# A graph recommender kernel: three superblocks per graph layer, two gathered categories per degree superblock, and a rearranged setup

**Profile.** The page is one execution under the profiler, slowest core; times in us unless marked ns, Lnnn a source line. Parts: engine busy times, 40 slices in busy tenths (PEclk is TensorE's granted clock), DMA queues, the critical chain, the costliest instruction groups (busy, mean ns, idle before and its releaser), DMA issues.

```text
span 3682.1 us, 66259 instructions
## 1 busy us (share of the span) xinstructions
PE 3313.3 (90%) x16014; PEld 1660.6 (45%) x16014; DVE 3147.1 (85%) x7109; ACT 2541.1 (69%) x5447; POOL 2800.8 (76%) x2092
## 2 busy tenths in 40 slices
PE   1288888997999999999999999999999999999990
PEld 0145544443445454444444444444444444444440
DVE  3788899897878788999999999999999999999970
ACT  2134447775767677777877778778777787787770
POOL 1167888777878675888888888888888888888886
PEclk9988999998999999999999999999999999999995
DMA  3334432222222222222222222222222222222211
GB/s 113 106 100 107 109 96 67 48 59 48 52 65 51 61 42 65 52 59 48 56 57 48 59 53 51 59 49 55 58 47 58 54 51 59 50 55 59 47 30 12
DMA packets 117368, 222.42 MB, mean 60 GB/s; under 512 B 83800, under 2 KB 89864, under 8 KB 100865
## 3 DMA queue, kind: packets, MB, share of 16 engines
q1 hardware_dynamic: 46980, 200.59, 16.2%
q0 software_dynamic: 69680, 19.34, 8.3%
q10 hardware_dynamic: 580, 1.00, 0.1%
HBM read 205.56 MB, written 13.04 MB: 59 GB/s over the span
## 4 chain that ended last, share of the span: by engine, by line
POOL 61%; issue 16%; PE 14%; DVE 4%; DMA 3%; another core or an unknown queue 2%; ACT 0%; POOLq 0%; ACTq 0%; SPq 0%; DVEq 0%
POOL gs L564 35%; PE bank L858 7%; POOL sqj L564 6%; POOL gdst L564 6%; POOL yd_d L671 5%; POOL wide L564 4%; PE bank L787 3%; POOL keys L564 2%; DMA cxp_d<-wide 1%; POOL nodemem L564 1%; PE bank L838 1%; PE bank L802 1%; PE bank L832 1%; DVE wide L1542 1%
## 5 line engine op out<-in xcount | busy, mean ns | idle before, releaser
L858 PE MATMUL bank<-wide,T 125*128 125x500 f16 x11620 | 2668.4, 377 | 85.9 <-DVE wide L1542 76.2
L1542 DVE TENSOR_SCALAR wide<-wide 125x1000 f16<-125x1000 f16 x5270 | 2284.2, 476 | 196.4 <-PE bank L858 185.5
L858 PEld LDWEIGHTS bank<-wide,T 125*128 125x128 f16 x11620 | 1112.3, 99 | 1466.9 <-issue 171.2
L564 POOL DMA_INDIRECT gs<-out_d,slot_src x946 | 1306.3, 1381 | 282.9 <-issue 273.8
L1001 ACT ACTIVATE wide<-dist,one 125x1000 f16<-125x1000 f16 x540 | 606.8, 1124 | 65.4 <-PE bank L858 39.7
L992 ACT ACTIVATE dist<-wide 125x1000 f16<-125x1000 f16 x540 | 553.8, 1026 | 68.0 <-DVE wide L1486 65.3
L564 POOL DMA_INDIRECT wide<-T_d,slot_cate x272 | 364.7, 1341 | 180.0 <-issue 158.9
L938 ACT ACTIVATE wide<-bank,sc_i 64x500 f32<-64x500 f32 x250 | 165.3, 669 | 333.0 <-PE bank L858 333.0
L957 ACT ACTIVATE wide<-wide,b,g 128x500 f32<-128x500 f32 x250 | 200.6, 803 | 175.6 <-DVE wide L1499 171.3
L564 POOL DMA_INDIRECT sqj<-dis_d,listmem x160 | 238.2, 1489 | 67.0 <-issue 64.5
L838 PEld LDWEIGHTS bank<-wm,wide 128*125 128x125 f32 x2000 | 266.0, 196 | 36.7 <-ACT wide L957 3.6
(11 more groups left out here) (224 smaller groups left out, 2282.3 us busy)
## 6 DMA issues: line engine op xcount, KB each, us to landing
wide<-cate_d SPq DMA_DIRECT2D x125, 1220.7 KB
nodemem<-in_node SPq DMA_DIRECT2D x50, 312.5 KB
gs<-out_d,slot_src POOLq DMA_INDIRECT x946
wide<-cxp_d SPq DMA_DIRECT2D x750, 15.6 KB
cxp_d<-wide SPq DMA_DIRECT2D x3, 1953.1 KB
wide<-T_d,slot_cate POOLq DMA_INDIRECT x272
wide<-in_cont SPq DMA_DIRECT2D x1, 3906.2 KB
u_d<-nodemem POOLq DMA_DIRECT2D x3, 976.6 KB, 6.1
```

Of the source, the lines that this page charges most:

```text
L564: G.indirect_dma_start(out=out, out_offset=None, in_=table, in_offset=bass.IndirectOffsetOnAxis(index, 0)).then_inc(done, 16)
L858: ins = mm(psA[q][b][:, 0:BLK], lhsT=T16[:, j, c, :], rhs=onehot[kt % RING][:, b * BLK:(b + 1) * BLK], start=kt == 0, stop=kt == count - 1 ...
L1542: made = V.tensor_scalar(onehot[kt % RING], cate_b[q][:, c, :], float(P * jj), None, ALU.is_equal)
```

**Timings so far.**

| what | us |
|---|---|
| median of three runs | 3698.2 |
| the profiled execution's own time | 3683.9 |
| its span | 3682.1 |
| TensorE busy, matmuls (share) | 3313.3 (90%) |
| VectorE busy | 3147.1 (85%) |
| GpSimd busy | 2800.8 (76%) |
| ScalarE busy | 2541.1 (69%) |
| mean granted TensorE clock | 0.967 |

**Task.**

```python
deg = segment_sum(ones(E), dst, N)
dis = where(deg > 0, rsqrt(maximum(deg, 1.0)), 0.0)
norm = dis[src] * dis[dst]
x = node_emb; out = x / 4
for _ in range(3):
    x = segment_sum(x[src] * norm[:, None], dst, N)
    out = out + x / 4
ce = cate_table[cf] * (cf != 0)[..., None]
cate_emb = layer_norm(ce.reshape(E, 5 * D) @ Wc + bc, ln1_g, ln1_b)
cxn = (cx - mu) * rsqrt(var + EPS) * bn_g + bn_b      # over all edges
cont_emb = layer_norm(cxn @ Wq + bq, ln2_g, ln2_b)
seq = layer_norm(relu(concat(cate_emb, cont_emb)) @ Wm + bm, ln3_g, ln3_b)
y = (concat(out[src], out[dst], seq) @ Wf + bf).reshape(-1)
```

**Modification.** The plan: each degree superblock gathers two categories; each layer has three superblocks, the last of which closes the pass and takes the node steps; the 48 gathers of a layer are issued together in its first superblock, and its 48 tiles are spread by a table over the three. Over the whole plan the gathered category parts go from 44 to 29.

```diff
     for r in range(RS_DEG - 1):
-        plan += [(1, [dict(cats=(0, 1) if r % 2 else (0, 1, 2), graph=(0, r), project=r)])]
+        plan += [(1, [dict(cats=(0, 1), graph=(0, r), project=r)])]
...
-    plan += [(1, [dict(active=True)]), (1, [dict(cats=(0, 1))])]
+    plan += [(1, [dict(active=True)])]
     for n in range(1, LAYERS + 1):
-        for r, cats in enumerate((((2,) if n == 1 else ()), (), (0,))):
-            plan += [(1, [dict(cats=cats, graph=(n, r), **(dict(close=n) if r == RS2 - 1 else {}))])]
-        plan += [(1, [dict(cats=(1, 2), nodes=n)])]
-        if n < LAYERS:
-            plan += [(1, [dict(cats=(0,))])]
+        plan += [(1, [dict(cats=(0, 1) if n == 1 else (0,), graph=(n, 0))]), (1, [dict(graph=(n, 1))])]
+        plan += [(1, [dict(graph=(n, 2), nodes=n, close=n)])]
...
+def distances(graph):
+    return not graph or graph[0] == 0 or graph[1] != 1
...
+ACTIVE_TILES = ([(t, 34 + 2 * t) for t in range(TOP)],
+                [(TOP + t, 2 + 2 * t) for t in range(3 * TOP)],
+                [(4 * TOP + t, 3 * t // 2) for t in range(TOP)] + [(5 * TOP + t, 14 + 3 * t // 2) for t in range(TOP)])
+AT_CLOSE = 26
+AT_NODE_STEPS = 34
+AT_NEXT_PASS = 47
...
-            def graph_gathers(n, r, h):
-                for t in range(TOP):
-                    at = r * ROUND + h * TOP + t
-                    gather(gath2[:, at, :], u_d[n - 1], packed[:, 0, at:at + 1], s_act_gath[2 * r + h])
+            def graph_gathers(n):
+                for t in range(SLOTS2):
+                    gather(gath2[:, t, :], u_d[n - 1], packed[:, 0, t:t + 1], s_act_gath[t // TOP])
...
-                if graph and graph[0]:
-                    for h in range(2):
-                        graph_gathers(*graph, h)
+                if graph and graph[0] and graph[1] == 0:
+                    graph_gathers(graph[0])
```

```diff
+HEADS = ((0, 112), (112, P))
+HC = CONT // 2
...
-            sp.dma_start(cate_i, cate).then_inc(s_cate, 16)
-            sp.dma_start(cont_f, cont.rearrange("s (c k) -> s c k", c=CONT)).then_inc(s_cont, 16)
+            for a, b in HEADS:
+                sp.dma_start(cont_f[a:b, :, :], cont[a:b, :].rearrange("s (c k) -> s c k", c=CONT)).then_inc(s_cont, 16)
...
+            def store_part(k, h):
+
+                sp.wait_ge(s_cxp[k], h + 1)
+                for a, b in HEADS:
+                    sp.dma_start(cxp_d[k][a:b, h * HC * SB:(h + 1) * HC * SB].rearrange("s (c k) -> s c k", c=HC),
+                                 cont_part[a:b, h * HC:(h + 1) * HC, :]).then_inc(s_pst[h], 16)
...
             for k in range(3):
-                sp.wait_ge(s_cxp, k + 1)
-                sp.dma_start(cxp_d[k].rearrange("s (c k) -> s c k", c=CONT), cont_part).then_inc(s_store, 16)
+                for h in range(2):
+                    store_part(k, h)
...
+            for a, b in HEADS:
+                act.dma_start(cate_i[a:b, :], cate[a:b, :]).then_inc(s_cate, 16)
...
+            for h in range(2):
+                for f in range(h * HC, (h + 1) * HC):
+                    ins = V.tensor_scalar(cont_part[:, f, :], cont_f[:, f, :], bstat[:, 0, f:f + 1], None, ALU.subtract)
+                link(ins)
+                dve.sem_inc(s_cxp[0], 1)
...
             for k in range(2):
+                for h in range(2):
+                    act.wait_ge(s_res[k], h + 1)
+                    act.wait_ge(s_pst[h], 32 * (k + 1))
+                    A(cont_part[:, h * HC:(h + 1) * HC, :], cont_f[:, h * HC:(h + 1) * HC, :], ACT.Copy).then_inc(s_cxp[k + 1], 1)
...
+            link(V.tensor_scalar(wqs[:, :], wq6[:, :], rq[:, 1:2], bng6[:, 0:1], ALU.mult, ALU.mult))
```

More of the change, by code:

```diff
@@ L125, in by_vector @@
         for p in sbs:
-            if p.get("graph") and p["graph"][0]:
+            if not distances(p.get("graph")):
                 found.add(i)
@@ L145 @@
 AT_TILE = [5 + 44 * t // (ROUND - 1) for t in range(ROUND)]
-ACT_LEAD = 8
+ACTIVE_TILES = ([(t, 34 + 2 * t) for t in range(TOP)],
[4 more added lines that the diff above has]
+AT_NEXT_PASS = 47
+ACT_LEAD = 6
+VECTOR_LEAD = 2
 F_MAX = 13
@@ L288, in rec_kernel @@
         nround2 = sb("nround2", [P, 2], i32)
-        bnp = sb("bnp", [P, 2, CONT])
+        bst6 = sb("bst6", [P, len(XPARTS), CONT])
+        bng6 = sb("bng6", [XROWS, 1])
+        bnb1 = sb("bnb1", [CONT, 1])
+        rq = sb("rq", [XROWS, 2])
+        wqs = sb("wqs", [XROWS, D])
         onesm = sb("onesm", [P, P])
@@ L342, in rec_kernel @@
         s_keyfill = sem("keys_filled")
-        s_cateh, s_cxp, s_store = sem("cate16_ready"), sem("features_part_ready"), sem("scratch_stored")
-        s_bs, s_bt, s_bsq, s_sqs, s_bv = sem("bn_sums"), sem("bn_totals"), sem("bn_centred"), sem("bn_squares"), sem("bn_sqrt")
+        s_cateh, s_store = sem("cate16_ready"), sem("cate16_stored")
+        s_cxp, s_res = [sem(f"features_part_ready{k}") for k in range(3)], [sem(f"features_rest_ready{k}") for k in range(2)]
+        s_pst = [sem(f"features_part_stored{h}") for h in range(2)]
+        s_bs, s_bt, s_bmean, s_sqs, s_bv = sem("bn_sums"), sem("bn_totals"), sem("bn_means"), sem("bn_squares"), sem("bn_sqrt")
         s_wc, s_tps, s_tev = sem("wc_ready"), sem("T_product"), sem("T_copied")
@@ L445, in node_step @@
             return m % 2, m // 2
-        def distances(graph):
-            return not graph or graph[0] == 0
         def skipped(cats):
@@ L460, in _ @@
             sp.dma_start(tabT, tableT).then_inc(s_tabT, 16)
-            sp.dma_start(cate_i, cate).then_inc(s_cate, 16)
-            sp.dma_start(cont_f, cont.rearrange("s (c k) -> s c k", c=CONT)).then_inc(s_cont, 16)
+            for a, b in HEADS:
+                sp.dma_start(cont_f[a:b, :, :], cont[a:b, :].rearrange("s (c k) -> s c k", c=CONT)).then_inc(s_cont, 16)
             def par(dst, src):
                 sp.dma_start(dst, src).then_inc(s_par, 16)
-            par(bnp[:, 0, :], rows(bn_g, CONT, P))
-            par(bnp[:, 1, :], rows(bn_b, CONT, P))
+            for g in range(len(XPARTS)):
+                par(bng6[g * CONT:(g + 1) * CONT, :], bn_g.rearrange("(c o) -> c o", o=1))
+            par(bnb1[:, :], bn_b.rearrange("(c o) -> c o", o=1))
             par(wq6[:, :], Wq6)
@@ L478, in _ @@
             par(bfb[:, :], rows(bf, 1, P))
-            sp.dma_start(slot_c[:, :, :, :], cate_tiles[0:NSLOT, :, :].rearrange("s p (c t) -> p s c t", c=CATE)[:, :, CATE - len(CATS):CATE, :]).then_inc(s_slots, 16)
             sp.wait_ge(s_cateh, 1)
[L482 to L485, removed]
+            for a, b in HEADS:
+                sp.dma_start(cate16_d[a:b, :], cate_h[a:b, :]).then_inc(s_store, 16)
             def load(i, q):
@@ L497, in load_features @@
                                  cxp_d[a][ds(i, 1), :].rearrange("o (c k) -> (o c) k", c=CONT)).then_inc(t_cx[q], 16)
-            sp.wait_ge(s_store, 16)
+            def store_part(k, h):
[3 more added lines that the diff above has]
+                                 cont_part[a:b, h * HC:(h + 1) * HC, :]).then_inc(s_pst[h], 16)
+            sp.wait_ge(s_store, 32)
             load_cate(0, 0)
+            sp.wait_ge(s_t16, 1)
+            for k, c in enumerate(CATS):
+                for a, b in HEADS:
+                    sp.dma_start(T16_d[k].rearrange("(j p) k -> p j k", p=P)[a:b, :, :], T16[a:b, :, c, :]).then_inc(s_t16st, 16)
             for k in range(3):
-                sp.wait_ge(s_cxp, k + 1)
-                sp.dma_start(cxp_d[k].rearrange("s (c k) -> s c k", c=CONT), cont_part).then_inc(s_store, 16)
+                for h in range(2):
+                    store_part(k, h)
             def load_nodes(m):
@@ L517, in _, with body @@
                 load_nodes(m)
-            def body(i, q, u, cats=(), first=False, graph=None, project=None, nodes=None, flags=False, scale=False, active=False, last=False):
+            def body(i, q, u, cats=(), first=False, graph=None, project=None, nodes=None, flags=False, scale=False, active=False, close=None, last=False):
                 prev = not first
@@ L638, in body, with more_rounds @@
                     out_gathers()
[L640 to L646, removed]
+            def more_rounds(n):
+                more = registers["more"]
+                with pool.If(more > 0):
+                    with pool.Fori(0, more) as r:
+                        for h in range(2):
+                            more_graph_gathers(n, r, h)
             def out_gathers():
@@ L732, in out_gathers @@
                 pool.dma_start(yd, yd_d.rearrange("(p c) o -> p (c o)", p=P)).then_inc(s_ydl, 16)
-            pool.wait_ge(s_t16st, 16 * len(CATS))
-            pool.wait_ge(s_slots, 16)
+            pool.wait_ge(s_t16st, 32 * len(CATS))
+            pool.wait_ge(s_slots, 32)
             pool.wait_ge(s_prep, 1)
-            pool.wait_ge(s_store, 64)
-            schedule(pool, body, between)
+            for h in range(2):
+                pool.wait_ge(s_pst[h], 96)
+            schedule(pool, body, lambda n: None)
         @block.tensor
@@ L868, in body @@
```

(169 more changed lines are left out.)

72 lines of the change are left out of this document (24 added, 48 removed).

**Predicted.** GpSimd would finish near 3440 us, so TensorE becomes the limit: 3588 + 15 tail - 65 setup - 50 idle + 55 extra work = 3543 us span; with about 14 us for the median, 3556 us, between 3500 and 3620.

**Effect.** The kernel now needs 2.7% less time.

The changed kernel took 3596.6 us (median of four runs, 3593.8 to 3600.1) against 3696.7 us for the kernel before in the same comparison: ratio 0.9734, 95% interval 0.9712 to 0.9757, so 2.7% faster. The profiled execution has a span of 3596.5 us against 3682.1, so 85.6 us of the 100 us between the medians show in the traces: the profiled execution of the kernel before was some 13 us faster than its median, that of the changed kernel 2 us slower.

A forecast was written before the change was run, and what follows sets the result against it.

The forecast's parts named there:

- GpSimd sets the end before, TensorE has some 90 us of slack, and after the change TensorE sets it: Whole span: GpSimd's edge gathers end at 3682 us, TensorE's last matmul near 3588; TensorE becomes the limit.
- GpSimd would finish near 3440 us: End of GpSimd's edge gathers: 3682 - 225 - 15, with the third layer's closing superblock six places earlier, about 160 us.
- The setup brings 65 us: Setup: wider-spread loads and stores, and halves overlapping the feature stores with arithmetic, save an estimated 65 us.
- the wider split: Setup loads and stores: 125 rows split into 112 and 13 should spread wider over the sixteen DMA engines.
- TensorE recovers 50 of its 130 us of idle time in the graph stages: Graph stages: TensorE gains perhaps 50 us of its 130 us of idle time.
- The plan's 15 gathered parts fewer cost 55 us of TensorE work: Category products: 15 x 20 matmuls at 0.23 us, less the short gathered products, add about 55 us on TensorE.
- The median lies 14 us above the profiled execution: Step from span to time: about 14 us added to the 3543 us span, giving 3556 us.
- TensorE's forecast of 60 us earlier: TensorE's end: 65 us gained in setup and 50 of idle time, less 55 of extra work.
- The forecast's way to a slower kernel: Setup and layers: DMA split brings nothing, TensorE keeps its idle time and pays 55 us; near 3715 us, slower 0.03.

**Why the prediction was right in the end and wrong in its terms.**

The main cause of the gain is that GpSimd's run of edge gathers no longer sets the end. Before, its last load was issued 81 us after TensorE's last products had begun; after, it is issued 46 us ahead of them. TensorE's own end moved by only 4.5 us (3586.0 to 3581.5), and the span fell by 85.6 us: by the 81 us of lateness and these 4.5.

- GpSimd sets the end before, TensorE has some 90 us of slack, and after the change TensorE sets it: right. With the new plan and the old setup the kernel took 3643.4 us, ratio 0.9889, with TensorE last by 41 us; with the new setup and the old plan 3660.5 us, ratio 0.9916, with GpSimd last by 95 us.
- GpSimd would finish near 3440 us, 225 us earlier by 65 for the setup and 160 for six superblocks of 26.5 us (the sum takes off 15 us more and gives no reason; the tail behind the last load was 14.7 us): too early by 96 us. The last load was issued at 3535.9 us, 131.5 us earlier than before. The store of the third layer's sums moved by 143 us, 47 from setup and degree pass and 96 from the plan, and the gathers behind it took 12 us longer (2282 us against 2270). The plan fell short because the superblocks that stayed carry all the graph tiles and the products of the dropped categories: a round of a layer took 131.8 us in three superblocks against 165.6 in five, and so saved 34 us where two superblocks were put at 53. It did not matter to the time, since GpSimd had slack all the same.
- The setup brings 65 us: it brought 40.5. The forecast counted on the wider split and had no rate for it. In the first 20 us the DMA engines' busy share rose from 0.36 to 0.97, but the rate only from 124 to 215 GB/s. The Trainium skill, on the page "DMA: Bandwidth & Descriptors", in the section "Why a DMA increments its semaphore by 16 and not by 1", says that a transfer uses the largest number of engines up to 16 that divides its leading size, which is 5 for 125 rows and 16 for 112. The two shares lie near 5 and 16 of 16 engines (0.31 and 1.0), and the rates show that the speed need not follow the share. ScalarE, moreover, sat 43 us in issuing the load of the tile indices, and began its feature sums at 52.6 us (61.7 before). With that load issued by SyncE it began them at 43.4 us, when the features landed, and the first superblock came another 9.3 us earlier. The larger part of what the setup gained lies behind the load: from the first sum to the first superblock it took 61.0 us instead of 92.4.
- TensorE recovers 50 of its 130 us of idle time in the graph stages: it recovered about 6. Its idle time from the first superblock to the end of the layers was 127.5 us, and is 121.4. The layers' part stayed at 25 to 27 us: there the products of the graph tiles now wait 16.4 us for ScalarE and VectorE where they waited 3.4, which uses up what the other products no longer wait. This is the step that failed most; the forecast named no wait that the plan would end.
- The plan's 15 gathered parts fewer cost 55 us of TensorE work: they cost 42 net. In the layers 10 parts cost 41.3 us. The 5 of the degree pass cost 1.8 us net: the category products of superblocks 0 to 13 took 15.8 us more, the dropped short ones 4.8 us less, and TensorE's other matmuls some 9 us less, at a granted clock of 0.95 instead of 0.91. The forecast had no term for the clock. With the third category put back in every second degree superblock the kernel was not faster (3602.8 us, ratio 0.977 against 0.9734).
- The median lies 14 us above the profiled execution: it lay 1.7 us below. The 14 us were the distance of one execution of the kernel before from its median.

So TensorE's forecast of 60 us earlier came out at 4.5: the idle time was over-sized by 44 us, the setup by 24.5, and the extra work by 13 the other way. The span was put at 3543 us and was 3596.5, 53.5 us more. That the time, put at 3556 us, was missed by 41 and lies inside the range of 3500 to 3620 is in part luck, since the 14 us for the median, which did not come, made up for some of it.

The forecast's way to a slower kernel had one thing right, that TensorE keeps its idle time. Its 3715 us does not follow from its terms: with no gain from setup or idle time they give 3588 + 55 + 15 + 14 = 3672 us, and the new plan with the old setup took 3643.4.

**What to carry to other kernels.**

When two engines are nearly full, write down the end of each and let a change move both; what the change is worth is the new maximum, and its halves need not add up (0.8% and 1.1% here, 2.7% together, the last measured apart). Work taken from the late engine is paid by the other: count it in that engine's instructions, and do not credit idle time until a wait is named that goes away. Before calling a transfer faster because more DMA engines carry it, look for a row of this rate on that many engines; and keep a load of many small pieces off the queue of an engine that has arithmetic next.

**What the runs showed of the hardware.**

- 2.7 times the DMA busy share gave 1.7 times the rate. In the first 20 us the kernel before, with its large loads in 125 rows, moved 124 GB/s at a share of 0.36, and the changed kernel, with 112 and 13 rows, 215 GB/s at 0.97. The rate was the same, 216 GB/s at 0.97, with the load of the tile indices out of that stretch, so its small pieces were not the reason. The three windows, in this order:

```profile
0.00:20.00 20.00, 6.53 (x13) 3.81 (x14) 4.51 (x15) 1.28 (x1) 3.54 (x11) 1.00 0.36 124
0.00:20.00 20.00, 0.00 (x0) 0.00 (x0) 0.23 (x3) 0.00 (x0) 7.89 (x12) 1.00 0.97 215
0.00:20.00 20.00, 0.00 (x0) 0.00 (x0) 0.23 (x3) 1.28 (x1) 7.89 (x12) 1.00 0.97 216
```

- A load of some 375 KB in pieces of 96 bytes held ScalarE 43.7 us in issuing it while the large loads were under way, and SyncE 10.5 us when it was issued at 36.6 us. The Trainium skill, on the page "DMA: Bandwidth & Descriptors", in the section "Issuing engines are not separate DMA queues", says that DMAs of all issuing engines run on the same 16 DMA engines, and that issuing them from several engines saves only the issuing time, usually small. What the move saved here was indeed ScalarE's issuing time, but that was not small; that the loads share the engines is tested by no run here.
- TensorE's granted clock, an average between its levels of 1.2 and 2.4 GHz, went with the plan of the degree stage: 0.95 to 0.98 of 2.4 GHz in three profiles with two gathered categories, 0.87 to 0.90 in three with a third in every second superblock. What lowered it is not shown. Between runs of one kernel it goes with the time: in the eight runs of the kernel before on one chip the slowest two, 3696.9 and 3697.9 us, have mean clocks of 0.960 and 0.964, the fastest three, about 3678.7 us, 0.967 to 0.968.
